# Reordering the second layer of a two-layer attention kernel, with the value layout on GpSimd

**Profiler page.** One profiled execution on the slowest core, in us unless ns is written; L12 is line 12 of the kernel. 1 busy time (PEld: TensorE's weight loads), 2 busy tenths in 40 slices (PEclk: granted clock), 3 DMA queues, 4 the chain that ended last, 5 costly groups with the idle time before them and its releaser, 6 DMA issues.

```text
span 47.9 us, 1702 instructions; the slowest of 8 cores (45.7 to 47.9 us)
## 1 busy us (share of the span) xinstructions
PE 40.7 (85%) x721; PEld 27.6 (58%) x725; DVE 27.0 (56%) x85; ACT 19.9 (42%) x47; POOL 11.9 (25%) x38
## 2 busy tenths in 40 slices
PE   2993599999949999989999999999999969597900
PEld 1320653884837769846888466867659946363500
DVE  1831328082799994990794972574979505047220
ACT  0929700038990291044712020069374199800400
POOL 4396035007999300000002451361000000000000
PEclk9999999999999999999999999999999999999995
DMA  0395800000000000000000000000000000002011
GB/s 0 61 205 54 265 17 0 0 0 0 14 0 0 0 0 0 14 0 0 7 0 14 0 0 0 0 0 0 0 14 0 0 0 14 0 0 78 4 48 42
DMA packets 1255, 1.02 MB, mean 21 GB/s; under 512 B 384, under 2 KB 1248, under 8 KB 1248
## 3 DMA queue, kind: packets, MB, share of 16 engines
q1 hardware_dynamic: 1104, 0.82, 8.2%
q10 hardware_dynamic: 144, 0.10, 0.7%
HBM read 0.72 MB, written 0.20 MB: 19 GB/s over the span
## 4 chain that ended last, share of the span: by engine, by line
PE 64%; DVE 12%; DMA 7%; ACT 6%; issue 4%; SPq 1%; DVEq 0%
PE ps L590 59%; DMA xin<-in_x 7%; DVE top L464 4%; DVE qx L474 3%; PE ps L741 2%; ACT pt L374 2%; ACT vx L363 2%; ACT p L369 1%; DVE att L516 1%; DVE qa L471 1%; PE ps L676 1%; DVE stats L426 1%; SPq L242 1%; DVE y L524 1%; DVE inv L514 1%
## 5 line engine op out<-in xcount | busy, mean ns | idle before, releaser
L590 PE MATMUL ps<-const-bfloat16-1.0 128*128 128x512 bf16 x27 | 10.4, 498 | 1.2 <-PEq L898 0.9
L262 POOL TENSOR_TENSOR rs<-mv,power 96x1 f32<-96x1 f32 x4 | 2.2, 549 | 13.8 <-DVE mv L436 13.8
L590 PEld LDWEIGHTS ps<-const-bfloat16-1.0 128*128 128x128 bf16 x31 | 3.4, 123 | 3.7 <-issue 3.3
L464 DVE TENSOR_REDUCE top<-ps 128x6 f32<-128x384 f32 x8 | 3.9, 554 | 1.2 <-PE ps L590 1.2
L590 PE MATMUL ps<-kx,q 32*32 32x120 f32 (+1 forms) x192 | 4.4, 289 | 0.0
L348 ACT ACTIVATE p<-ps 128x768 f32<-128x768 f32 x4 | 3.2, 804 | 2.1 <-PE ps L590 2.0
L590 PE MATMUL ps<-qx,k 32*64 32x192 f32 x64 | 3.5, 332 | 0.3 <-DVE qx L474 0.2
L590 PEld LDWEIGHTS ps<-stats,group 97*96 97x96 f32 x18 | 2.2, 200 | 2.5 <-issue 2.4
L590 PEld LDWEIGHTS ps<-vx,p 128*64 128x64 f32 x96 | 3.2, 137 | 0.8 <-issue 0.6
L590 PE MATMUL ps<-vx,p 128*64 128x18 f32 x96 | 3.5, 212 | 0.1
L590 PEld LDWEIGHTS ps<-kx,q 32*32 32x32 f32 (+1 forms) x192 | 2.7, 112 | 1.5 <-issue 1.5
(11 more groups left out here) (79 smaller groups left out, 71.4 us busy)
## 6 DMA issues: line engine op xcount, KB each, us to landing
late_s<-in_late SPq DMA_DIRECT2D x1, 241.0 KB, 4.7
xin<-in_x SPq DMA_DIRECT2D x2, 96.0 KB, 2.9
next_s<-in_next SPq DMA_DIRECT2D x1, 162.0 KB, 4.5
early_s<-in_early ACTq DMA_DIRECT2D x1, 98.0 KB, 2.7
out_dram<-y SPq DMA_DIRECT2D x1, 96.0 KB, 1.7
out_dram<-y SPq DMA_DIRECT2D x2, 48.0 KB, 1.7
hot_s<-in_hot SPq DMA_DIRECT2D x1, 4.0 KB, 3.9
pen_s<-in_pen SPq DMA_DIRECT2D x1, 7.5 KB, 4.1
```

The costliest lines, as they stand in the source:

```text
L262: pool.tensor_tensor(rs[layer][i][:, :], mv[layer][i][:, 1:2], power[:, :], ALU.pow).then_inc(rstd[layer][i], 1)
L464: ins = dve.tensor_reduce(top0[:, i, pw, w, :, D0:SLOTS * HEAD_ROWS:HEAD_ROWS], s, AX.X, ALU.max)
L590: return pe.matmul(out_, lhsT, rhs, start=start, stop=stop)
```

**Timings so far.**

| | before |
|---|---|
| median of 3 runs | 50.78 us (50.32 to 51.46) |
| the profiled execution: its own time | 50.65 us |
| its span on the slowest core | 47.9 us |
| TensorE matmuls busy | 40.7 us (85%), x721 |
| VectorE busy | 27.0 us (56%), x85 |
| ScalarE busy | 19.9 us (42%), x47 |
| GpSimd busy | 11.9 us (25%), x38 |
| TensorE on the chain that ended last | 64% |
| VectorE, DMA, ScalarE on it | 12%, 7%, 6% |
| matmuls of constants 128x512 | 10.4 us, x27 |

**Computes.**

```python
x = x + _L0_conv_ref(_gn(x), w_qkv, b_qkv, w_proj, b_proj)
# layer 1, on xh = _gn(x):
q = _conv1x1(xh, Wq); k, v = jnp.split(_conv1x1(xh, Wkv), 2, axis=1)
dots = jnp.stack([einsum('bhdxy,bhdxy->bhxy', q, k_pad[:, :, :, i:i + H, j:j + W]) for i, j in offsets], -1) * SCALE
attn = jax.nn.softmax(dots, axis=-1)
out = sum(attn[:, :, None, :, :, w] * v_pad[:, :, :, i:i + H, j:j + W] for w, (i, j) in enumerate(offsets))
x = x + _conv1x1(out.reshape(B, INNER, H, W), Wo) + bo[None, :, None, None]
```

**Change tried.** Image 0's exclusion, both chunks, moves ahead of the layer's projections, and its two chunks are scored back to back. ScalarE now copies the projected values in one instruction to a new tile `v1`, and GpSimd lays them out in `vx1` in two copies; to that end the halo tile is padded with zeros to 64 keys for the first head. Image 1's turned chunk 0 is copied by VectorE, and its turned chunk 1 is split by band between ScalarE and VectorE. On ScalarE image 1's values move ahead of image 1's first exponentials. On TensorE both images are weighed before image 0's transpose and output projection, and image 0's residual on VectorE moves behind image 1's divisions. There are fewer `keep_awake` calls.

```diff
--- before.py
+++ after.py
@@ -129,8 +129,9 @@
         on0 = both("on0", [C, PIX])
 
         q1 = both("q1", [INNER, BANDS, TILES, QUERIES])
-        halo = both("halo", [C, BANDS, TILES, KEYS])
+        halo = both("halo", [C, BANDS, TILES, WIN])
         kx1 = both("kx1", [INNER, HEADS_UP, PW, PW])
+        v1 = both("v1", [KEY_ROWS, BANDS, TILES, ROW_GROUPS, D1])
         vx1 = both("vx1", [128, BANDS, TILES, ROW_GROUPS, WIDE])
         top1 = both("top1", [128, CHUNKS, 2, BLOCKS])
         less1 = both("less1", [128, CHUNKS, 2, BLOCKS, KEYS])
@@ -223,12 +224,12 @@
         out_full, res_done = layers("out_full"), layers("res_done")
         place_in, hots_done, far_done = sem("place_in"), sem("hots_done"), sem("far_done")
         q1_done, k1_done, v1_done = sems("q1_done"), sems("k1_done"), sems("v1_done")
-        halo_done = sems("halo_done")
+        halo_done, v1_copied, pt1_first_done = sems("halo_done"), sems("v1_copied"), sems("pt1_first_done")
         scored1, top1_done, less1_done, p1_done = sems("scored1"), sems("top1_done"), sems("less1_done"), sems("p1_done")
         p1_turned, pt1_done, outs1_full = sems("p1_turned"), sems("pt1_done"), sems("outs1_full")
         inv1_done, att1_done, att1_turned, on1_done = sems("inv1_done"), sems("att1_done"), sems("att1_turned"), sems("on1_done")
 
-        DVE_FILLS, POOL_CONST, POOL_TOP, POOL_EDGE = 5, 2, 3, 15
+        DVE_FILLS, POOL_CONST, POOL_TOP, POOL_EDGE = 5, 2, 3, 17
         GROUP, PLACES0 = 4, 3
 
         block = ctx.enter_context(nc.Block())
@@ -266,8 +267,16 @@
                 for s in range(BANDS):
                     for t in range(0, TILES, 2):
                         r, c = corner(s, t)
-                        pool.tensor_copy(halo[i][:, s, t:t + 2, :].rearrange("c t (a b) -> c t a b", a=HR),
+                        pool.tensor_copy(halo[i][:, s, t:t + 2, 0:KEYS].rearrange("c t (a b) -> c t a b", a=HR),
                                          moving(xh1[i][:, r, c:c + HC], [[TR * PW, 2], [PW, HR], [1, HC]])).then_inc(halo_done[i], 1)
+
+            def own_values1(i):
+                pool.wait_ge(halo_done[1], 2 * BANDS)
+                pool.wait_ge(v1_copied[i], 1)
+                for e in range(HEADS_UP):
+                    rows, at = slice(WIN * e, WIN * e + KEYS), e * (D1 + 1)
+                    pool.tensor_copy(vx1[i][rows, :, :, :, at:at + D1].rearrange("p s t g d -> p (s t g) d"),
+                                     v1[i][rows, :, :, :, :].rearrange("p s t g d -> p (s t g) d")).then_inc(v1_done[i], 1)
 
 
             pool.memset(group[0:C, :, :, :], 1.0).then_inc(group_done, 1)
@@ -293,10 +302,11 @@
                 pool.memset(xh1[i][:, :, :], 0.0).then_inc(pool_fills, 1)
                 pool.memset(vx1[i][:, :, :, :, :], 0.0).then_inc(pool_fills, 1)
                 pool.memset(p1[i][:, :, :, :, :].rearrange("p c g s (e k) -> p (c g s e) k", e=HEADS_UP)[:, :, KEYS:WIN], 0.0).then_inc(pool_fills, 1)
+                pool.memset(halo[i][:, :, :, KEYS:WIN], 0.0).then_inc(pool_fills, 1)
             pool.wait_ge(place_in, 32)
             pool.tensor_copy(hots[:, :, :], hot_s[:, :].unsqueeze(1).broadcast_to([PLACES, TILES, QUERIES])).then_inc(hots_done, 1)
             pool.tensor_copy(far[:, :], pen_s[:, :]).then_inc(far_done, 1)
-            pool.wait_ge(pool_fills, POOL_TOP + 4 * MINE)
+            pool.wait_ge(pool_fills, POOL_TOP + 5 * MINE)
             for i in range(MINE):
                 for e in range(HEADS_UP):
                     at = e * (D1 + 1) + D1
@@ -307,6 +317,8 @@
             halos(0)
             inverse_root(1, 1)
             halos(1)
+            own_values1(0)
+            own_values1(1)
 
         @block.scalar
         def _(act):
@@ -356,13 +368,8 @@
                 act.activation(q1[i][:, :, :, :].rearrange("p s t q -> p (s t q)"), queries_bank1(i), ACT.Copy).then_inc(q1_done[i], 1)
 
             def values1(i):
-                act.wait_ge(pool_fills, POOL_EDGE)
                 act.wait_ge(v_full[1][i], 1)
-                for e in range(HEADS_UP):
-                    rows, at = slice(WIN * e, WIN * e + KEYS), e * (D1 + 1)
-                    ins = act.activation(vx1[i][rows, :, :, :, at:at + D1].rearrange("p s t g d -> p (s t g) d"),
-                                         values_bank1(i)[rows, :].rearrange("p (u d) -> p u d", d=D1), ACT.Copy)
-                ins.then_inc(v1_done[i], 1)
+                act.activation(v1[i][:, :, :, :, :].rearrange("p s t g d -> p (s t g d)"), values_bank1(i)[0:KEY_ROWS, :], ACT.Copy).then_inc(v1_copied[i], 1)
 
             def exponentials1(i, c):
                 act.wait_ge(less1_done[i], c + 1)
@@ -370,8 +377,12 @@
                                less1[i][:, c, :, :, :].rearrange("p g u k -> p (g u) k"), ACT.Exp, scale=SCALE1).then_inc(p1_done[i], 1)
 
             def copy_turned1(i, c):
-                act.wait_ge(p1_turned[i], c + 1)
+                act.wait_ge(p1_turned[i], BANDS * (c + 1))
                 act.activation(pt1[i][:, c, :, :, :].rearrange("p s g q -> p s (g q)"), two_banks1(i, c)[0:KEY_ROWS, :, 0:PIX], ACT.Copy).then_inc(pt1_done[i], 1)
+
+            def copy_turned_first1():
+                act.wait_ge(p1_turned[1], BANDS * (CHUNKS - 1) + 1)
+                act.activation(pt1[1][:, 1, 0, :, :].rearrange("p g q -> p (g q)"), two_banks1(1, 1)[0:KEY_ROWS, 0, 0:PIX], ACT.Copy).then_inc(pt1_first_done[1], 1)
 
             def copy_on1(i, part=0):
                 first, last = parts(i)[part]
@@ -409,12 +420,11 @@
             queries1(1)
             copy_turned1(0, 0)
             exponentials1(0, 1)
+            values1(1)
             exponentials1(1, 0)
             copy_turned1(0, 1)
             exponentials1(1, 1)
-            values1(1)
-            copy_turned1(1, 0)
-            copy_turned1(1, 1)
+            copy_turned_first1()
             copy_on1(0)
             copy_on1(1, 0)
             copy_on1(1, 1)
@@ -504,6 +514,14 @@
                 dve.wait_ge(top1_done[i], c + 1)
                 dve.tensor_tensor(less1[i][:, c, :, :, :], scores1(i, c).rearrange("p g (u k) -> p g u k", u=BLOCKS),
                                   top1[i][:, c, :, :].unsqueeze(3).broadcast_to([128, 2, BLOCKS, KEYS]), ALU.subtract).then_inc(less1_done[i], 1)
+
+            def copy_turned1(i, c):
+                dve.wait_ge(p1_turned[i], BANDS * (c + 1))
+                dve.tensor_copy(pt1[i][:, c, :, :, :].rearrange("p s g q -> p s (g q)"), two_banks1(i, c)[0:KEY_ROWS, :, 0:PIX]).then_inc(pt1_done[i], 1)
+
+            def copy_turned_last1():
+                dve.wait_ge(p1_turned[1], BANDS * CHUNKS)
+                dve.tensor_copy(pt1[1][:, 1, 1, :, :].rearrange("p g q -> p (g q)"), two_banks1(1, 1)[0:KEY_ROWS, 1, 0:PIX]).then_inc(pt1_done[1], 1)
 
             def divide1(i, part=0):
                 first, last = parts(i)[part]
@@ -571,19 +589,22 @@
             maxima1(0, 0)
             normalize1(1)
             lowered1(0, 0)
+            maxima1(0, 1)
             keys1(1)
-            maxima1(0, 1)
             lowered1(0, 1)
             maxima1(1, 0)
             lowered1(1, 0)
             maxima1(1, 1)
             lowered1(1, 1)
+            copy_turned1(1, 0)
             divide1(0)
-            residual1(0)
+            copy_turned_last1()
             divide1(1, 0)
             divide1(1, 1)
+            residual1(0)
             residual1(1, 0)
             residual1(1, 1)
+
         @block.tensor
         def _(pe):
             def mm(out_, lhsT, rhs, start=True, stop=True):
@@ -699,7 +720,7 @@
                     pe.wait_ge(res_done[0][1], 1)
                     pe.wait_ge(on0_done[1], 1)
                 if (i, c) == (1, 0):
-                    pe.wait_ge(v1_done[0], 1)
+                    pe.wait_ge(v1_copied[0], 1)
                 if (i, c) == (1, 1):
                     pe.wait_ge(k1_done[1], 1)
                     pe.wait_ge(q1_done[1], 1)
@@ -718,8 +739,9 @@
                     pe.wait_ge(halo_done[i], 2 * (s + 1))
                     for t in range(TILES):
                         for e in range(HEADS_UP):
-                            at = (s * TILES + t) * n
-                            ins = mm(values_bank1(i)[WIN * e:WIN * e + KEYS, at:at + n], halo[i][:, s, t, :], wv[:, e])
+
+                            at, keys = (s * TILES + t) * n, (WIN, KEYS)[e]
+                            ins = mm(values_bank1(i)[WIN * e:WIN * e + keys, at:at + n], halo[i][:, s, t, 0:keys], wv[:, e])
                 ins.then_inc(v_full[1][i], 1)
 
             def score1(i, c):
@@ -739,14 +761,17 @@
                 for s in range(BANDS):
                     for g in range(2):
                         ins = pe.transpose(two_banks1(i, c)[0:KEY_ROWS, s, g * 128:(g + 1) * 128], p1[i][:, c, g, s, 0:KEY_ROWS], const["ident"])
-                ins.then_inc(p1_turned[i], 1)
+                    ins.then_inc(p1_turned[i], 1)
 
             def weigh1(i, c):
-                pe.wait_ge(v1_done[i], 1)
```

(33 more changed lines are left out.)

**Predicted.** Layer 1 was taken as bound by a chain passing between TensorE, VectorE and ScalarE, no engine alone. A 2.4 us gain at the last weighing less 0.3 given back made 2.1: 50.78 - 2.1 = 48.7 us, range 47.6 to 50.0.

**Effect.** Change in run time: -4.7%.

The new kernel takes 48.16 us (median of 4 runs, 48.08 to 48.38) against 50.94 us for the old one beside it; the ratio is 0.953, 95% interval 0.944 to 0.963. The forecast was 48.7 us, range 47.6 to 50.0.

The account below looks back on a forecast made before the run.

Parts of the forecast that it names:

- the first term: Layer 1's last weighing: starts at about 40.4 instead of 42.87, a gain of 2.4 us.
- the second: Image 0's transpose and projection fall partly between the last weighing and image 1's transposes, giving back 0.3 us.
- the early first scores: Start of layer 1: exclusion in the normalization's shadow and two constant matmuls gone; scores start near 28.95, 0.75 us less.
- The lead: The first scores' head start in layer 1 survives to the last exponentials, at 38.68 before and near 37.8 after.
- The last weighing starts earlier: End of layer 1: nothing of ScalarE's queue of value and turned copies is left; start about 40.4, 2.4 us gained.
- The halves: Before the last weighing: the turned chunk, ready near 39.3, is copied in halves by two engines; weighing starts about 40.4.
- the 0.3 us to be given back: Image 0's transpose and projection fall partly between the last weighing and image 1's transposes, costing 0.3 us.
- GpSimd, held: GpSimd's two value copies take at most 2.4, likely 1.6 us; image 1's values ready near 38.6, before use near 39.3.
- The strongest way to the other side: GpSimd's image 1 copies exceed 3 us and the tail's clock falls: ends near 51.5; slower by over 2%: chance 0.04.

**Why the prediction was right, and where it was not.**

The stretch of layer 1, from its first statistics matmul to the end of the last residual, fell from 20.91 to 18.22 us. This gain of 2.69 us has two causes of like size. With all of ScalarE's old copies put back into the new kernel, the stretch grew from 18.22 to 19.51 us, so **the relief of ScalarE's queue is worth 1.29 us**. **The remaining 1.40 us (20.91 - 19.51) come from TensorE's list**: with only its eight constant matmuls dropped, the old kernel's stretch fell by 0.76 us to 20.15, and the new order gives the last 0.64 us: 0.14 up to the last exponential, 0.50 behind it. VectorE's few reordered calls and the padded halo are counted in with that order. The split depends on the path: put back into the new kernel, the same eight matmuls cost 1.26 us, and why is not shown. ScalarE's relief alone and the new order alone in the old kernel were not tried, so 1.29 and 1.40 us hold for this path only.

- **The time and its range.** 48.7 us was forecast, 48.16 measured, inside 47.6 to 50.0. The forecast sum was 2.1 us (2.4 at the last weighing, less 0.3 given back); the stretch lost 2.69, as the first term was somewhat larger and the second nothing. That the whole time fell by as much, 50.94 to 48.16, is in part luck: the slowest core's span fell by 1.7 us only (47.9 to 46.2, layer 1 began 0.96 us later on it), and 0.8 us went from the part of the time outside the span, which the forecast did not touch and no run explains.
- **Missed: the cause of the early first scores.** The forecast had them 0.75 us earlier because the exclusion moved into the shadow of the normalization and two fillers were gone. They came 0.55 us earlier (4.76 to 4.21 after the layer's first statistics matmul), and all of it by the fillers: the old kernel without the eight dropped ones, exclusion still behind the projections, has them at 4.21 as well, and the new kernel with the eight put back has them at 4.92. The early exclusion delays what it was to hide behind: it stands ahead of the output projection that feeds VectorE, and image 0 is normalized at 2.47 instead of 2.21 (2.10 in the old order without fillers). What it saves behind the normalization it costs ahead of it.
- **The lead does last to the last exponentials.** 0.9 us was forecast, 1.10 measured (13.73 to 12.63). From the kernels by steps, 0.53 comes from the fillers (13.20 without them), 0.14 from the new order (13.06), 0.43 from image 0's shorter value copy on ScalarE: 0.6 us in one instruction where two took 1.2.
- **The last weighing starts earlier: 2.4 us forecast, 2.68 measured.** Beyond the lead, 4.20 us between last exponential and last weighing became 2.62. The forecast put this on ScalarE's queue of value copies and turned copies, with image 0's projection and fillers behind it, and had image 1's turned chunk copied in halves by two engines. The halves are the step that fails: with the turned chunks whole on ScalarE again the stretch is 18.21 us, unchanged. What counts is that the value copy left the place behind the last exponential (0.59 us in all with the values alone put back, 1.29 with the turned copies as well), and that TensorE weighs image 1 ahead of image 0's projection: with the old tail order back the stretch grew by 0.86 us, all between the last exponential and the last weighing.
- **Missed: the 0.3 us to be given back.** The forecast let image 0's transpose and projection, now behind the weighings, cost that much. From the start of the last weighing to the end it is 2.98 us before and 2.97 after. On the slowest core of the new kernel image 0's projection runs at 41.55, while VectorE divides the first part of image 1 until 42.09; TensorE would have waited for that division anyway.
- **GpSimd, held.** At most 2.4 and likely 1.6 us were forecast for two copies; they took 1.32, 629 ns each, and end at 39.12 on the slowest core, 1.05 us ahead of image 1's first weighing at 40.17. The strongest way to the other side, copies of over 3 us together with a clock that falls in the tail, did not come about: in the four executions of the new kernel no core's mean granted clock was under 0.991. The Trainium skill, "GPSIMD Engine Reference", section "3.1 Elementwise — side-by-side cycle accounting", has 768 ns for 512 elements as its best case; the trace has 629, and the measurement decides.

**What to carry to other kernels.**

All of this is from one kernel only. A filler, a matmul of constants whose output nobody reads, is not free where TensorE's list holds the chain: ask of each whether the next real matmul's inputs are ready when it is issued; eight of them were 0.76 us of a 20.91 us stretch, and 1.26 us in the new order. Moving work "into the shadow" of a wait helps only if it does not stand ahead of what ends that wait. And on an engine that works in order, first take away the copy that stands between a chain's last producer and its consumer; splitting the copies behind it brought nothing here once that one was gone (18.21 against 18.22 us), but 0.70 us while it still stood there.

**What the hardware showed that was not expected.**

**The same code arrives at layer 1 at different times.** In one execution of the new kernel layer 1 began at 22.68 us on core 2 and 25.91 on core 0. Core 2's projections of layer 0, then core 0's, from the timelines:

```profile
6.74 0.67 PE L611 MATMUL ps<-xh,wk 97*128 97x256 f32 x2 [0.38 <-DVE xh L451]
7.24 0.59 PE L611 MATMUL ps<-xh,wq 97*128 97x256 f32 x2
```

```profile
8.69 1.06 PE L611 MATMUL ps<-xh,wk 97*128 97x256 f32 x2
9.54 1.06 PE L611 MATMUL ps<-xh,wq 97*128 97x256 f32 x2
```

Two matmuls take 1.06 us for 0.59, while the granted clock reads 1.00 on both cores in that stretch; on core 0 they do so until near 12 us. The Trainium skill, "TensorE: Matmul & The Clock Gate", section "Seeing it yourself", warns that the recorded clock events can't be fully trusted; the trace agrees, with 1.06 against 0.59 us at a recorded 1.00. This start reaches the time of the slowest core: the kernel with the turned chunks back on ScalarE took 46.69 us and the new one 48.16, in different chip sessions, with stretches of 18.21 and 18.22 us. In its profiled execution, where one core began layer 1 at 26.04, that kernel took 48.32 us too, with a span of 46.3 us; in its four fastest no span is over 44.7. What makes a core start one way or the other was not tried. Its lesson is that a time of the whole kernel can't tell variants of half a microsecond apart here, and a stretch counted from a common instruction can.

**TensorE's clock can fall while it is busy.** In the profiled execution of the kernel with all of ScalarE's old copies, core 6 ran at half clock from 36 to 42 us (columns of the view of windows: stretch, length and busy time of each engine, PEclk, DMA share, GB/s):

```profile
34.00:36.00 2.00, 1.57 (x38) 0.91 (x38) 0.38 (x1) 1.64 (x4) 0.00 (x0) 0.92 0.03 8
36.00:38.00 2.00, 2.00 (x52) 1.24 (x46) 1.63 (x3) 0.66 (x2) 0.00 (x0) 0.50 0.00 0
38.00:40.00 2.00, 2.00 (x31) 1.88 (x29) 1.00 (x2) 0.14 (x1) 0.00 (x0) 0.50 0.00 0
40.00:42.00 2.00, 2.00 (x39) 1.37 (x37) 0.00 (x0) 1.44 (x3) 0.00 (x0) 0.50 0.00 0
42.00:44.00 2.00, 1.84 (x70) 1.48 (x70) 0.68 (x2) 1.62 (x4) 0.00 (x0) 0.87 0.04 8
```

The fall lies in the first row, in whose 2.00 us TensorE was busy for 1.57; its longest idle time just before was 0.90 us, up to 34.4. 0.50 is the lower of its two levels, 1.2 GHz for 2.4. This core's stretch was 21.61 us, the other seven's 19.50 to 19.52: 2.1 us, more than any single part of the change is worth. In the profiled execution of the new kernel, which has the same list on TensorE, no core shows such a fall in layer 1; its stretches agree within 0.03 us on all eight. Nor does it take fewer fillers: in one execution of the old kernel, with all of its fillers, one core had a mean clock of 0.919 and a span of 49.0 us, the seven others 45.8 to 47.6.
